# Void slots that gather 2048 different rows, ranks ahead of the shared expert, and one-hot rows split over GpSimd and ScalarE

### What does this kernel compute?

```python
logits = x @ gate_w.T                          # 2048 x 64
topv, topi = jax.lax.top_k(logits, TOP_K)      # TOP_K = 8
rw = jax.nn.softmax(topv, axis=-1)
W = zeros((N, E)).at[arange(N)[:, None], topi].set(rw)
gu = jnp.einsum('nh,eih->nei', x, gu_w)        # E = 64, 2 I = 128, H = 256
gate, up = gu[..., :I], gu[..., I:]
inter_w = jax.nn.silu(gate) * up * W[:, :, None]
out = jnp.einsum('nei,ehi->nh', inter_w, dp_w)
sh_inter = jax.nn.silu(x @ sh_gate_w.T) * (x @ sh_up_w.T)
out = out + jax.nn.sigmoid(x @ sh_gate1_w.T) * (sh_inter @ sh_down_w.T)
```

### What was edited?

Void slots: token numbers start from 1 in the one-hot product, so a void slot is told by a sum of 0, and it is then given the row p + 128 * (tile mod 16) in place of row 0. Ranks: the matmuls of counts and ranks stand ahead of shared-expert groups 1 to 3, and the down products of the shared expert stand after the list matmuls of each tile. One-hot rows: GpSimd makes 4 of 8 (5 before), ScalarE the other 4 as relu(1 - |iota - row|) (VectorE made 3 before), in a ring of three buffers (two before) that lies in the last quarter of the down weights' room; that quarter of the weights is loaded when the lists are done. The second layer's weights are loaded after the last store of a unit.

```diff
+            spread = sb(st, "spread", [P, 2 * UNITS0])
...
-            half_h = flat_h.bitcast(F16)
+            RING = 3 * E0 * D // 4
+            half_room = room[:, RING:].bitcast(F16)
             OPN, OJN = TOPK * P, TOPK * 2 * UNITS0
-            op16 = [half_h[:, n * OPN:(n + 1) * OPN].rearrange("p (k n) -> p k n", k=TOPK) for n in range(2)]
-            oj16 = [half_h[:, 2 * OPN + n * OJN:2 * OPN + (n + 1) * OJN].rearrange("p (k n) -> p k n", k=TOPK)
-                    for n in range(2)]
+            op16, oj16 = [], []
+            for n in range(3):
+                at = n * (OPN + OJN)
+                op16.append(half_room[:, at:at + OPN].rearrange("p (k n) -> p k n", k=TOPK))
+                oj16.append(half_room[:, at + OPN:at + OPN + OJN].rearrange("p (k n) -> p k n", k=TOPK))
...
+            S_BANK0 = (2, 3, 6, 7)
+            KP = 4
...
-                    for n in range(4):
+                    for n in range(3):
                         cols = slice(n * E0 * D // 4, (n + 1) * E0 * D // 4)
                         sp.dma_start(room[0:H, cols], a["down0"][:, cols]).then_inc(s_wdn, 16)
                     sp.wait_ge(s_m, NG)
                     sp.wait_ge(s_shgu, NG)
                     sp.dma_start(big[:, TAIL:], a["gu0"][:, TAIL:]).then_inc(s_tail, 16)
+                    sp.wait_ge(s_l, NT)
+                    sp.dma_start(room[0:H, RING:], a["down0"][:, RING:]).then_inc(s_wdn, 16)
                     for u in range(UNITS0):
                         sp.wait_ge(s_ye, u + 1)
                         sp.dma_start(y_dram[u * 2 * P:(u + 1) * 2 * P, :].rearrange("(i p) d -> p i d", p=P),
                                      ys[:, u % 2, :, :]).then_inc(s_yst[u % 2], 16)
-                        if u == UNITS0 - 2:
-                            sp.wait_ge(s_gu, UNITS0)
-                            sp.dma_start(w_row, a["wmod1"]).then_inc(s_wmod1, 16)
-                            sp.dma_start(c_row, a["c1"].to_broadcast([P, BATCH * D])).then_inc(s_wmod1, 16)
-                            for n, w in enumerate(("wq1", "wk1", "wv1")):
-                                sp.dma_start(wqkv1[:, n], a[w].rearrange("(k p) n -> p k n", p=P)).then_inc(s_w1, 16)
+                    sp.dma_start(w_row, a["wmod1"]).then_inc(s_wmod1, 16)
+                    sp.dma_start(c_row, a["c1"].to_broadcast([P, BATCH * D])).then_inc(s_wmod1, 16)
+                    for n, w in enumerate(("wq1", "wk1", "wv1")):
+                        sp.dma_start(wqkv1[:, n], a[w].rearrange("(k p) n -> p k n", p=P)).then_inc(s_w1, 16)
...
+                    shared(0)
                     logits(3)
-                    shared(0)
-                    shared(1)
                     pe.wait_ge(s_cst, 2)
                     pe.wait_ge(s_m, 2)
                     within(0, True)
                     before(0)
                     for t in range(TB):
                         nc.tensor.matmul(bank(1), ones16[:, :], tiles_of(t, TB), start=t == 0, stop=False)
-                    shared(2)
-                    shared(3)
                     pe.wait_ge(s_m, NG)
                     for t in range(NT):
-                        last = nc.tensor.matmul(ps[0:E0, 2, 0:1], m16[:, t, :], ones16[:, 0:1], start=t == 0,
+                        last = nc.tensor.matmul(ps[0:E0, 5, 0:1], m16[:, t, :], ones16[:, 0:1], start=t == 0,
                                                 stop=t == NT - 1)
                     last.then_inc(s_cnt, 1)
                     within(1, False)
                     before(1)
                     pe.wait_ge(s_q, 1)
-                    nc.tensor.matmul(ps[0:E0, 2, 1:2], tri16[0:E0, 0:E0], q16[:, 0:1], start=True,
-                                     stop=True).then_inc(s_end, 1)
                     for n in range(BATCH):
                         nc.tensor.matmul(bank(n), q16[:, :], bc(later16[:, :], 1, TB), start=False,
                                          stop=True).then_inc(s_rank, 1)
+                    nc.tensor.matmul(ps[0:E0, 5, 1:2], tri16[0:E0, 0:E0], q16[:, 0:1], start=True,
+                                     stop=True).then_inc(s_end, 1)
+                    shared(1)
+                    shared(2)
+                    shared(3)
+                    pe.wait_ge(s_past, 1)
+                    nc.tensor.matmul(ps[0:1, 5, P:P + 2 * UNITS0], ones16[0:E0, 0:1], past16[:, :], start=True,
+                                     stop=True).then_inc(s_eb, 1)
                     pe.wait_ge(s_shd, 16)
-                    for t in range(4):
-                        shared_down(t)
-                    pe.wait_ge(s_past, 1)
-                    nc.tensor.matmul(ps[0:1, 2, P:P + 2 * UNITS0], ones16[0:E0, 0:1], past16[:, :], start=True,
-                                     stop=True).then_inc(s_eb, 1)
                     for t in range(NT):
-                        if t + 4 < NT:
-                            shared_down(t + 4)
                         pe.wait_ge(s_op, t + 1)
+                        pe.wait_ge(s_opa, t + 1)
                         pe.wait_ge(s_oj, t + 1)
                         for k in range(TOPK):
-                            last = nc.tensor.matmul(ps[:, 3, 0:2 * UNITS0], op16[t % 2][:, k, :], oj16[t % 2][:, k, :],
+                            last = nc.tensor.matmul(ps[:, 4, 0:2 * UNITS0], op16[t % 3][:, k, :], oj16[t % 3][:, k, :],
                                                     start=t == 0 and k == 0, stop=t == NT - 1 and k == TOPK - 1)
                         last.then_inc(s_l, 1)
+                        shared_down(t)
...
+                    pe.wait_ge(s_regs, 1)
                     pe.wait_ge(s_she, NT)
                     pe.wait_ge(s_wgu, 16 * 7)
                     pe.wait_ge(s_tail, 16)
-                    pe.wait_ge(s_wdn, 16 * 4)
-                    pe.wait_ge(s_regs, 1)
                     for u in range(UNITS0 + 3):
                         if u < UNITS0:
                             turn(u)
@@ -1172,6 +1175,8 @@
                             gate_up(u - 1)
                         if 0 <= u - 2 < UNITS0:
                             turn_back(u - 2)
+                        if u == 3:
+                            pe.wait_ge(s_wdn, 16 * 4)
                         if u >= 3:
                             down(u - 3)
...
+                    logits_out(2)
                     exponentials(0)
-                    logits_out(2)
+                    copied(3)
                     exponentials(1)
-                    copied(3)
                     exponentials(2)
                     logits_out(3)
                     exponentials(3)
...
                     act.wait_ge(s_gate, 1)
                     act.wait_ge(s_xst, 16 * NG)
+                    act.wait_ge(s_slot, 1)
+
+                    def distances(t):
+                        if t >= 3:
+                            act.wait_ge(s_l, t - 2)
+                        for k in range(KP, TOPK):
+                            n = t * TOPK + k
+                            last = nc.scalar.activation(op16[t % 3][:, k, :], iota16[:, 0:P], ACT.Abs,
+                                                        bias=nrow_f[:, n:n + 1])
+                        last.then_inc(s_dist, 1)
+
+                    def hits(t):
+                        act.wait_ge(s_dist, t + 1)
+                        nc.scalar.activation(op16[t % 3][:, KP:, :], op16[t % 3][:, KP:, :], ACT.Relu, bias=1.0,
+                                             scale=-1.0).then_inc(s_opa, 1)
+
+                    def shared_out(t):
+                        act.wait_ge(s_shd_p, t + 1)
+                        nc.scalar.activation(xn[:, t, :], ps[:, S_BANK0[t % 4], 0:D], ACT.Copy,
+                                             scale=esg[:, t:t + 1]).then_inc(s_she, 1)
+
+                    distances(0)
                     for t in range(NT):
-                        act.wait_ge(s_shd_p, t + 1)
-                        nc.scalar.activation(xn[:, t, :], ps[:, 4 + t % 4, 0:D], ACT.Copy,
-                                             scale=esg[:, t:t + 1]).then_inc(s_she, 1)
+                        if t + 1 < NT:
+                            distances(t + 1)
+                        hits(t)
+                        if t >= 2:
+                            shared_out(t - 2)
+                    shared_out(NT - 2)
+                    shared_out(NT - 1)
...
-                    dve.wait_ge(s_end, 1)
-                    link(nc.vector.tensor_copy(ends[:, :], ps[0:E0, 2, 1:2]))
-                    dve.wait_ge(s_cst, 3)
-                    nc.vector.tensor_scalar(past16[:, :], iota16[0:E0, :], ends[:, :], None,
-                                            ALU.is_ge).then_inc(s_past, 1)
...
+                    def one_hot_tiles(t):
+                        if t >= 3:
+                            dve.wait_ge(s_l, t - 2)
+                        for k in range(TOPK):
+                            n = t * TOPK + k
```

(77 more changed lines are left out.)

### What did one profiled run look like?

One profiled execution on the slowest core, in us unless ns is written; L12 is line 12 of the kernel. 1 busy time (PEld: TensorE's weight loads), 2 busy tenths in 40 slices (PEclk: granted clock), 3 DMA queues, 4 the chain that ended last, 5 costly groups with the idle time before them and its releaser, 6 DMA issues. The chain is left out here.

```text
span 1278.1 us, 17395 instructions
## 1 busy us (share of the span) xinstructions
PE 981.9 (77%) x5364; PEld 637.1 (50%) x5364; DVE 786.7 (62%) x2293; ACT 492.0 (38%) x1051; POOL 533.7 (42%) x562
## 2 busy tenths in 40 slices
PE   7899877799999977400000698999998889999897
PEld 6666744677777756300000343333332357778565
DVE  6468769145545412156644578888889388967465
ACT  3321231244444423100000346777776563443553
POOL 3200069776666644177777452111111134353000
PEclk9999875799999989655555799999999999999899
DMA  4050350466666788533333262222221310110001
GB/s 151 21 241 34 84 116 1 120 203 193 190 194 189 179 122 130 163 102 97 103 98 96 85 214 71 69 68 67 75 61 23 102 54 26 38 50 14 0 17 50
DMA packets 74523, 125.01 MB, mean 98 GB/s; under 512 B 12283, under 2 KB 52289, under 8 KB 73025
## 3 DMA queue, kind: packets, MB, share of 16 engines
q1 hardware_dynamic: 58944, 81.80, 20.6%
q0 software_dynamic: 15360, 41.96, 14.3%
q10 hardware_dynamic: 128, 0.13, 0.0%
HBM read 83.80 MB, written 35.66 MB: 93 GB/s over the span
## 5 line engine op out<-in xcount | busy, mean ns | idle before, releaser
L1508 POOL DMA_INDIRECT h_t<-modulated_rows,ga_rows x192 | 181.8, 947 | 92.3 <-PE ps L1116 54.1
L1995 DVE CUSTOM_DVE_ANT_0 masked<-ps,causal 128x128 f32<-128x128 f32 (+7 forms) x256 | 181.4, 754 | 40.6 <-PE ps L1794 39.4
L145 PE MATMUL ps<-consts,xn 128*128 128x128 f32 x128 | 20.3, 311 | 193.6 <-PEq L78 104.5
L1520 POOL DMA_INDIRECT big<-expert_rows,slot x128 | 125.7, 982 | 78.9 <-issue 40.5
L1415 DVE COPY h_t<-ps 128x512 f32<-128x512 f32 x96 | 66.4, 692 | 103.5 <-PE ps L1158 55.4
L1975 ACT ACTIVATE xn<-ps 128x512 f32<-128x512 f32 (+3 forms) x256 | 111.7, 512 | 44.6 <-PE ps L1816 43.7
L1429 DVE SCALAR_TENSOR_TENSOR xn<-big,weights,xn 128x256 f32<-128x256 f32 x128 | 62.5, 488 | 91.8 <-DMA big<-expert_rows,slot 87.8
L145 PEld LDWEIGHTS ps<-consts,xn 128*128 128x128 f32 x128 | 17.1, 162 | 198.6 <-issue 110.2
L1244 ACT COPY h_t<-ps 128x512 f32<-128x512 f32 x96 | 56.2, 586 | 144.1 <-PE ps L1116 143.9
L1158 PE MATMUL ps<-room,rows_b 64*128 x384 | 110.5, 409 | 0.0
L1136 PE MATMUL ps<-big,h_t 128*128 x768 | 106.8, 284 | 0.0
(11 more groups left out here) (317 smaller groups left out, 2224.1 us busy)
## 6 DMA issues: line engine op xcount, KB each, us to landing
expert_rows<-h_t SPq DMA_DIRECT2D x96, 256.0 KB, 2.8
qk<-qk_parts SPq DMA_DIRECT2D x72, 128.0 KB, 2.7
big<-in_gu SPq DMA_DIRECT2D x8, 1024.0 KB, 11.6
qk_parts<-parts SPq DMA_DIRECT2D x16, 384.0 KB, 2.6
raw<-in_mlp SPq DMA_DIRECT2D x16, 384.0 KB, 3.1
room<-in_down SPq DMA_DIRECT2D x4, 1024.0 KB, 14.9
h_t<-modulated_rows,ga_rows POOLq DMA_INDIRECT x192
h_t<-qk_parts SPq DMA_DIRECT2D x24, 128.0 KB, 2.7
```

Source lines behind the costliest of these rows:

```text
L1508: nc.gpsimd.indirect_dma_start(xg[:, u % 4, i, :], None, row_dram, bass.IndirectOffsetOnAxis(ap=idxg[:, 2 * u + i:2 * u + i + 1].bitcast(U ...
L1520: nc.gpsimd.indirect_dma_start(yg[:, t % 2, k, :], None, y_dram, bass.IndirectOffsetOnAxis(ap=slots[:, n:n + 1].bitcast(U32), axis=0))\
L1995: nc.vector.tensor_tensor_reduce(masked[:, at % 2, 0:k], ps[:, bank:bank + (k + GW - 1) // GW, :] .rearrange("p a n -> p (a n)")[:, 0:k], ...
```

### How fast was the old version?

| what | value |
|---|---|
| median of 3 runs | 1279.42 us (1278.87 to 1280.63) |
| the profiled execution's own time | 1279.9 us |
| its span in the trace | 1278.1 us |
| PE / DVE / ACT / POOL busy | 77% / 62% / 38% / 42% of the span |
| first GpSimd one-hot row | 176.4 us into the span |
| first gather of rows for a unit | 227.3 us |
| first gather back of expert rows | 537.5 us |
| last gather back | 704.9 us |

### Did it help?

Faster: a run takes 3.7% less time than it did.

The changed kernel takes 1234.71 us (median of 4 runs, 1231.64 to 1236.5) against 1280.03 us for the kernel before in the same comparison: 45.3 us less, a ratio of 0.9625 with a 95% interval of 0.9604 to 0.9646. The profiled execution's span is 1232.6 us (before 1278.1 us).

A forecast was written before the change was run, and what follows sets the result against it. The prediction took the expert stage as a chain of four stretches, two of them shortened: units 31 us plus ranks and lists 7 us gives 38 us less, 1241 us, with a range of 1232 to 1253 us.

The forecast's parts named there:

- The units: Expert units, first gather to last store: spread rows and later second-layer loads end them at 505 us, not 537.5; 31 us counted.
- one row 128 times: Gathers for void tiles behind the last expert, from 440 us: each reads a single row 128 times, while DMA falls to 127 GB/s.
- The other explanation: Rival in the units: mixed gathers and stores, not the repeated row, slow stores; units win nothing; with slower lists 1287 us.
- Ranks: Before the lists: counts come 8 us earlier, but one-hot rows still follow shared products, at about 174 us against 176.4; about 2 us.
- Lists: One-hot lists, 16 tiles: 2.62 us a tile on low-clock TensorE in place of 2.98 us; 6 us saved, 5 counted.
- 3.5 us a tile: Lists, part of the 1287 us rival: ScalarE's new chain of distances and hits takes this long and the lists lose 8 us.
- The gather back: After the units: paced by GpSimd's issue at 1.31 us each, starts earlier by the whole sum; nothing later depends on anything else.

### Why was the prediction right, and which term was too small?

The main cause of the measured 45.3 us is the row that void slots read. With every void slot on row 0 and all else as changed, the kernel took 1257.97 us, 23.3 us more than with 2048 rows (1234.71 us); with the spread rows alone, the kernel before went from 1279.6 to 1255.62 us, 24.0 us. That is a little over half; the rest is earlier ranks and lists (13.4 us in the trace) and the second layer's loads that no longer stand ahead of the last store (4.7 us). One fixed row other than 0 (row 1024) was as slow, 1257.3 us.

**The units: 31 us were forecast, 31.8 us came.** The prediction said that from 440 us the gathers reach tiles that are all void, that these read one row 128 times and hold up the stores, and that without it the last store would be done at 505 us with nothing gained ahead of the units. The gathers began 13.4 us earlier than before, and 505 less 13.4 is 491.6 us; the first gather back came at 492.3 us. From the first gather to the first gather back the stretch fell from 310.2 to 278.4 us. The two causes in it, which the prediction did not price apart, are 23.3 us for the row and, for the second layer's loads that no longer stand ahead of the last store, 7.8 us by the same stretch (286.2 us with the loads put back, 278.4 us without). By the time of the whole kernel the loads are 4.7 us; the traced execution with the loads put back had its first gather 2.4 us earlier, at 211.5 us. The other explanation that the prediction weighed, that the stores are slow because gathers and stores mix, falls: with the spread rows alone the mix stayed, and VectorE's waits for stores from 420 to 560 us fell from 47.3 to 2.4 us.

What "one row 128 times" does was only partly right. With one row per void tile and another row for the next tile, the kernel kept all of its gain (1235.01 us), although a gather packet took 285 ns against 164 ns. Only with the same row in gather after gather did a packet take 532 ns, and then the 16 engines no longer moved a unit's gathers and stores in the 2.7 us that TensorE takes for it. An estimate from the packet times: in 20 us, 7.35 units, the changed kernel moved 719 packets of gathers and 1904 of stores, which is 98 and 259 for each unit, and 16 engines have 16 x 2.72 = 43.5 us in that time. A packet of the stores took 44 to 45 ns in every case. So a unit needs 28 us of engine time with different rows, 39 us with one row per tile, 57 us with row 1024 in all gathers and 64 us with row 0 in all. The first two fit into 43.5 us and cost next to nothing, the last two do not fit. No run lies between 39 and 57 us.

The waits also cost TensorE its clock, which the prediction did not name. In the kernel before, the granted clock was 0.83 from 460 to 470 us and 0.66 from 470 to 480 us, behind waits for the stores; with the spread rows alone it was 1.00 in both. The kernel before (the third column from the end is the clock):

```profile
460.00:470.00 10.00, 4.63 (x19) 3.34 (x18) 0.89 (x2) 1.50 (x4) 3.26 (x4) 0.83 0.86 98
470.00:480.00 10.00, 7.57 (x28) 5.47 (x29) 3.04 (x7) 1.59 (x4) 1.89 (x2) 0.66 0.79 145
```

How much of the 23 to 24 us is the waiting and how much the clock was not separated.

The Trainium skill, "DMA: Bandwidth & Descriptors", section "Issuing engines are not separate DMA queues", says that DMAs started by different engines end up on the same 16 DMA engines and interleave. The traces agree: the stores are issued by SyncE and the gathers by GpSimd, and the stores landed after 7.2 us beside slow gathers and after 2.4 us beside fast ones.

**Ranks: 2 us were forecast at the first one-hot row, 6.6 us came (176.4 to 169.8 us). This is the step that missed.** GpSimd's one-hot rows need two things: GpSimd must have finished the shared expert's products, and the slot rows that VectorE makes from the counts of tokens per expert must be there. The prediction said that the one-hot rows "still" follow the products, at about 174 us against 176.4 us. That read the kernel before wrongly. There the products were done at 172.0 us, and the one-hot rows started 4.4 us later, when the slot rows were ready:

```profile
170.78 1.26 POOL L1489 TENSOR_TENSOR room<-room 64x512 f32<-64x512 f32 x1 [0.45 <-ACT room L1231]
...
176.02 0.23 DVE L1368 CAST slot_row<-slot_part 128x128 f32<-128x128 int32 x1
...
176.43 9.14 POOL L1499 TENSOR_SCALAR h_t<-iota,slot_row 128x128 f16<-128x128 f16 x14 [4.38 <-issue]
```

So the earlier counts were worth more than the prediction gave them. In the changed kernel the slot rows were there at 166.8 us, and now the products, done at 169.7 us, were the last; the one-hot rows started at 169.8 us. The products themselves came 2.3 us earlier. That this is close to the 2 us forecast is no confirmation, since 176.4 us had not been a time of the products. The other 4.3 us are the wait for the slot rows, which is gone.

The place of shared groups 1 to 3, from which the forecast took its gain, is hardly what did it. With these three groups ahead of the counts again, the kernel took 1234.85 us, no more than the changed one: the slot rows then came last, at 170.4 us, and the first one-hot row was only 0.8 us later. The counts came at 164.1 us in that run, 6.0 us earlier than in the kernel before, with these groups in the same order as there. What is left between those two kernels is the first shared group ahead of the last logits, with ScalarE's copy ahead of it, and TensorE's clock. The granted clock from 155 to 160 us was 0.50 (1.2 GHz) in the kernel before and 1.00 (2.4 GHz) in the changed kernel. Before, TensorE stood idle for 1.91 us ahead of the last logits; after, the first shared group fills this gap. These are the matmuls from 152 us on, before and after:

```profile
154.61 3.68 PE L1010 MATMUL ps<-big,h_t 128*128 128x66 f32 x16 [1.91 <-ACT h_t L1184]
158.08 5.27 PE L1020 MATMUL ps<-h_t,big 128*128 128x512 f32 x8
```

```profile
152.85 1.88 PE L1026 MATMUL ps<-h_t,big 128*128 128x512 f32 x4
...
154.57 1.90 PE L1016 MATMUL ps<-big,h_t 128*128 128x66 f32 x16
```

The same 16 logits matmuls took 3.68 us and then 1.90 us, and two shared groups took 5.27 us before, where three took 5.42 us after. All six traces with the new order of the first shared group and of ScalarE's copy ahead of it had the clock at 1.00 from 155 to 160 us, and both traces with the old order had 0.50. The fall itself came ahead of the gap: from 150 to 155 us the clock was 0.61 in the kernel before, and in four of the six traces with the new order it was 0.66, yet there it was back at 1.00 by 155 us. That the filled gap brings the clock back was not tried by itself. The Trainium skill, "TensorE: Matmul & The Clock Gate", Part 1, has the throttled clock as the default and activity as what releases it; the two orders fit that.

**Lists: 5 us were counted of an expected 6, 6.8 us came** (50.9 us down to 44.1 us from the first one-hot row to the first gather). TensorE at its low clock set the pace, as forecast, at 2.55 us a tile and not 2.62 us, in place of 2.98 us. GpSimd's four rows and ScalarE's four were fast enough: ScalarE needs 1.28 us for its distances, 0.61 us for the hits and 0.46 us for the shared expert's output, not the 3.5 us a tile that the prediction feared. In two of the six traces with these lists TensorE's clock was at 0.99 or 1.00 from 195 to 200 us and not at 0.50, and the stretch took 41.4 us in place of 44.1. The split of the rows, the third buffer and the place of the shared expert's down products were not tried apart.

**Nothing later took it back.** The gather back took 167.7 us after and 167.4 us before, paced by GpSimd's issue as forecast.

The sum of the forecast was 38 us and that of the traces 13.4 + 31.8 = 45.2 us; the 7 us between them are 4.6 us of the first one-hot row (nearly all of it the wait for the slot rows that the prediction had left out), 1.8 us of the lists and 0.8 us of the units.

### What carries over to other kernels?

Padding that is read by indirect DMA should not name one row: where a stream of gathers reads the same row, its packets slow down, and other transfers on those engines land later (the stores after 11.0 us in place of 2.4 us with row 0 in all gathers, though one of their own packets took 44 ns as against 45). Read the packet time of each queue (share of the engines times the stretch, over packets) beside the bytes; a busy share that rises while the bytes fall (0.64 to 0.85, and 188 to 127 GB/s, in the kernel before at 440 us) is the sign. A high share alone is not: with one row per tile it was 0.90 to 0.97 from 440 to 470 us at 188 to 202 GB/s, and nothing was lost. An earlier result is worth only what its consumer's other input allows, so read from the trace when each input is ready and which comes last, before and after, and before pricing matmuls at the clock of the old trace, see whether the new order fills the gap ahead of them.

### What did the runs show of the hardware?

In the stretch from 440 to 460 us a gather packet took 164 ns with different rows, 285 ns with one row per gather and another in the next, 532 ns with row 0 in all gathers, and 466 ns with row 1024 in all (75.8% of 320 us over 520 packets). That repetition across gathers costs more than repetition within one was not expected; why it does stays open, as the runs show only the times. It also stays open how few different rows would do: 16 were enough. From 460 to 480 us the four were 164, 333, 471 and 440 ns, in the same order as they stand above: the rank of the first three holds, and of the two fixed rows row 0 was the slower in both stretches, though the kernels took the same time.
